# Fused adaLN block: the prologue done batch by batch, gate limits moved behind attention

## The diff under test

- Norm statistics, deviation and normalisation are done for chunks 0 and 1 and then for chunks 2 and 3. In each batch ScalarE modulates the first chunk and VectorE the second.
- The projections of chunks 0 and 3 use PSUM banks 4 to 7, those of chunks 1 and 2 use banks 0 to 3; before, all used banks 4 to 7 in turn. The encoder's products go to banks 6 and 7 (batch 0) and 2 and 3 (batch 1).
- The encoder products of batch 1 are issued behind the values of the first pair of heads, and the running sums of batch 1 stand behind them.
- The weights of values, encoder values and output are split in separate pieces and later; GpSimd's first split waits for the normalised chunks, the split of the encoder's key weights for the second projection copy.
- The four gate operations move from between the projections to VectorE's program just before `attention_low(0, 0)`.
- The second norm computes the same, with its helper functions split in smaller ones.

```diff
+        def prj_bank(c, u):
+
+            return ps[:, u + (4 if c in (0, 3) else 0), :]
+
+        def enc_bank(b, i):
+
+            return (6, 2)[b] + i
...
             sp.dma_start(tab, tables).then_inc(ld_tab, 16)
...
-            gp.tensor_tensor(wal[:, 0:V0], wst[:, 0:V0], wah[:, 0:V0], ALU.subtract).then_inc(wa_lo, 1)
+            def weights_lo(k, c0, c1):
+                gp.wait_ge(wa_hi, k)
+                gp.tensor_tensor(wal[:, c0:c1], wst[:, c0:c1], wah[:, c0:c1], ALU.subtract).then_inc(wa_lo, 1)
+
+            gp.wait_ge(xn_done, 2)
+            weights_lo(1, 0, V0)
             gp.wait_ge(ke_hi, 1)
+            gp.wait_ge(prj_hi, 2)
             gp.tensor_tensor(kel, ke32, keh, ALU.subtract).then_inc(ke_lo, 1)
+            weights_lo(2, VE0, O0)
+            weights_lo(3, V0, VE0)
             gp.wait_ge(hl_done, CH)
-            gp.wait_ge(wa_hi, 2)
-            gp.tensor_tensor(wal[:, V0:O0], wst[:, V0:O0], wah[:, V0:O0], ALU.subtract).then_inc(wa_lo, 1)
-            gp.wait_ge(wa_hi, 3)
...
             for hf in range(2):
                 gp.memset(v_at[hf][:, :, :, HD:HD + 1], 1.0)
                 gp.memset(v_at[hf][:, :, :, VW - 1:VW], 0.0).then_inc(slot_columns, 1)
...
+                b = c // 2
+                nc.scalar.activation(hTf[:, 512 * c:512 * c + 512], ps[:, 2 + c, :], ACT.Identity, bias=modT[:, 0, b:b + 1],
+                                     scale=modT[:, 1, b:b + 1]).then_inc(hTf_act, 1)
+                act.wait_ge(hTf_act, b + 1)
+
+            def hidden_hi(c):
+
+                if c % 2:
+                    act.wait_ge(hTf_done, c // 2 + 1)
+                nc.scalar.activation(hh[:, 512 * c:512 * c + 512], hTf[:, 512 * c:512 * c + 512], ACT.Copy).then_inc(hh_done, 1)
...
+            modulate(0)
             hidden_hi(0)
-            weights_hi(ld_wv, V0, O0)
-            weights_hi(ld_wo, O0, WA)
-            act.wait_ge(setup_done, 1)
+            hidden_hi(1)
+            stddev(2, slice(BT, TILES))
             def projections_hi(c):
...
-            for b in range(B):
-                projections_hi(2 * b)
-                encoder_hi(b)
-                projections_hi(2 * b + 1)
+            projections_hi(0)
+            projections_hi(1)
+            weights_hi(ld_wv, VE0, O0)
+            modulate(2)
+            hidden_hi(2)
+            hidden_hi(3)
+            weights_hi(ld_wv, V0, VE0)
+            act.wait_ge(setup_done, 1)
+            encoder_hi(0)
+            projections_hi(2)
+            weights_hi(ld_wo, O0, WA)
+            projections_hi(3)
...
+            values_hi(0, 0)
+            encoder_hi(1)
+            running_sums_hi(0)
             nc.scalar.preload_act_table(ACT.Square)
             for i, (kind, n, kk) in enumerate(SEQ):
                 if kind == "scores":
                     square(i, NU * n + kk)
...
+                if kind == "scores" and n == 0 and kk == 3:
+                    running_sums_hi(1)
...
+            tiles_of = [slice(0, BT), slice(BT, TILES)]
+            for b in range(B):
+                for t in range(BT * b, BT * (b + 1)):
+                    if t % CT == 0:
+                        v.wait_ge(ld_x[t // CT], 16)
+                    row_stats(t)
+                aggregate(range(BT * b, BT * (b + 1)), BT * b)
+                variance(tiles_of[b])
+                if b == 0:
+                    deviation(1, tiles_of[0])
+                    for c in (0, 1):
+                        normalise(c)
             v.wait_ge(mod_ps, 1)
-            nc.vector.tensor_copy(modT[:].rearrange("p m b -> p (m b)"), ps[:, 6, 0:8])
...
             link(last)
             v.sem_inc(modT_done, 1)
-            modulate(0)
+            modulate(1)
             hidden_lo(0)
-
-            v.wait_ge(setup_done, 1)
+            hidden_lo(1)
+            v.wait_ge(mod_ps, 2)
+            nc.vector.tensor_copy(gate[:].rearrange("p m d -> p (m d)"), ps[:, 1, :]).then_inc(mod_out, 1)
+            deviation(2, tiles_of[1])
+            for c in (2, 3):
+                normalise(c)
             def projections_lo(c):
                 for u in range(4):
...
@@ -829,19 +861,15 @@
                                                in1=ch[:, N * b:N * b + N], op0=ALU.mult, op1=ALU.subtract).then_inc(clo_done, 1)
             projections_lo(0)
-            link(nc.vector.tensor_scalar(gtmp, gate[:], 0.0, 2.0, ALU.is_ge, ALU.mult))
-            link(nc.vector.scalar_tensor_tensor(out=gate[:], in0=gtmp, scalar=-1.0, in1=gate[:],
-                                                op0=ALU.add, op1=ALU.mult))
-            link(nc.vector.tensor_scalar(gate[:], gate[:], 0.25, None, ALU.max))
-            nc.vector.scalar_tensor_tensor(out=gate[:], in0=gtmp, scalar=-1.0, in1=gate[:],
-                                           op0=ALU.add, op1=ALU.mult).then_inc(gates_done, 1)
+            projections_lo(1)
+            modulate(3)
+            hidden_lo(2)
+            hidden_lo(3)
+            v.wait_ge(setup_done, 1)
             encoder_lo(0)
-            projections_lo(1)
             running_sums(0)
             projections_lo(2)
-            encoder_lo(1)
             projections_lo(3)
-            running_sums(1)
...
@@ -850,8 +878,11 @@
                                         v_at[n % 2][:, :, :, 0:HD], ALU.subtract).then_inc(v_lo, 1)
             values_lo(0, 0)
+            encoder_lo(1)
+            running_sums(1)
             running_sums_lo(0)
-            v.wait_ge(wa_lo, 3)
+            v.wait_ge(wa_lo, 4)
+            v.wait_ge(scan_done, 2)
             def low(g):
...
             nc.vector.tensor_copy(id16, id32[:])
+            link(nc.vector.tensor_scalar(gtmp, gate[:], 0.0, 2.0, ALU.is_ge, ALU.mult))
+            link(nc.vector.scalar_tensor_tensor(out=gate[:], in0=gtmp, scalar=-1.0, in1=gate[:],
+                                                op0=ALU.add, op1=ALU.mult))
+            link(nc.vector.tensor_scalar(gate[:], gate[:], 0.25, None, ALU.max))
+            link(nc.vector.scalar_tensor_tensor(out=gate[:], in0=gtmp, scalar=-1.0, in1=gate[:],
+                                           op0=ALU.add, op1=ALU.mult))
             v.sem_inc(at_lo, 2)
             attention_low(0, 0)
...
+                last.then_inc(tr_done, 1)
             pe.wait_ge(ld_wm, 16)
             pe.wait_ge(silu_done, 1)
             for m, col in enumerate((0, 1, 3, 4)):
-                mm(ps[:, 6, 2 * m:2 * m + 2], wms[:, col * D:(col + 1) * D], scT[:], start=True, stop=True)
+                last = mm(ps[:, 6, 2 * m:2 * m + 2], wms[:, col * D:(col + 1) * D], scT[:], start=True, stop=True)
+            last.then_inc(mod_ps, 1)
...
+            transposes(0)
+            transposes(1)
             pe.wait_ge(scb_done, 1)
...
-            pe.wait_ge(ld_id, 16)
-            transposes(0, xn)
-
-
-            pe.wait_ge(wa_lo, 1)
-            pe.wait_ge(mod_out, 1)
...
                 pe.wait_ge(hl_done, c + 1)
                 for u in range(4):
-                    if c:
-                        pe.wait_ge(prj_out, c * 4 + (u + 1 - 4))
+                    if c == 0 and u == 2:
+                        pe.wait_ge(mod_out, 1)
+                    if c == 1 and u == 1:
+                        pe.wait_ge(mod_out, 2)
+                    if c == 2:
+                        pe.wait_ge(prj_out, 4 + u + 1)
+                    if c == 3 and u == 2:
+                        pe.wait_ge(enc_lo, 2)
                     w = Q0 + P * u
-                    three(ps[:, 4 + u, :], wah[:, w:w + P], wal[:, w:w + P], hh[:, 512 * c:512 * (c + 1)], hl[:, 512 * c:512 * (c + 1)])\
+                    three(prj_bank(c, u), wah[:, w:w + P], wal[:, w:w + P], hh[:, 512 * c:512 * (c + 1)], hl[:, 512 * c:512 * (c + 1)])\
                         .then_inc(prj_ps, 1)
...
+                pe.wait_ge(prj_out, 4 + 8 * b)
...
-            pe.wait_ge(hTf_done, 2)
-            pe.wait_ge(hTf_act, 2)
-            for b in range(B):
-                project_rows(2 * b)
-                project_encoder(b)
-                project_rows(2 * b + 1)
+            pe.wait_ge(wa_lo, 1)
+            project_rows(0)
+            project_rows(1)
+            transposes(2)
+            transposes(3)
+            project_encoder(0)
+            project_rows(2)
+            project_rows(3)
...
-            pe.wait_ge(enc_lo, 2 * B)
-            pe.wait_ge(prj_out, 16)
...
-            for i in range(LAG):
+            pe.wait_ge(wa_lo, 3)
+            pe.wait_ge(prj_out, 10)
+            issue(0)
+            project_encoder(1)
+            pe.wait_ge(enc_lo, 2 * B)
+            pe.wait_ge(prj_out, 16)
+            for i in range(1, LAG):
                 issue(i)
```

More of the change, by code:

```diff
@@ L207, in adaln_block @@
         gate = sb("gate", [P, 4, P], F32)
-        gtmp = view(43008, [4, P], F32)
+        gtmp = view(20480, [4, P], F32)
         hc = sb("hc", [P, BT], F32)
@@ L511, in _ @@
                 gp.memset(v_at[hf][:, :, :, VW - 1:VW], 0.0).then_inc(slot_columns, 1)
+            weights_lo(4, O0, WA)
```

(108 more changed lines are left out.)

7 lines of the change are left out of this document (1 added, 6 removed).

## What the kernel has to compute

```python
def taylor_exp(x):                        # FD = 16 features per head
    x2 = (x[..., :, None] * x[..., None, :]).reshape(*x.shape[:-1], FD * FD) / R2
    return jnp.concatenate([jnp.ones_like(x[..., :1]), x / RRD, x2 / RD], axis=-1)

x = L0_attn_x                             # (2, 1024, 128): 2 batches of 1024 rows
mod = (_silu(L0_c) @ L0_wmod).reshape(2, 6, 1, -1)
sa, ca, ga, sb, cb, gb = (mod[:, i] for i in range(6))
ga = (2 * (ga >= 0) - 1) * jnp.maximum(jnp.abs(ga), 0.25)     # the gates, limited
gb = (2 * (gb >= 0) - 1) * jnp.maximum(jnp.abs(gb), 0.25)
h = _layernorm(x, axis=-1) * (1 + ca) + sa
# attention: q, k (16 heads x 16), v (16 heads x 64) from h; k_enc, v_enc from the first 64 rows
A_qk  = jnp.tril(einsum(taylor_exp(q), taylor_exp(k)))        # 1024 x 1024 for each head
out   = (A_qk @ v + (taylor_exp(q) @ taylor_exp(k_enc).T) @ v_enc) * z
x = x + ga * (out @ Wout.T)
h = _layernorm(x, axis=-1) * (1 + cb) + sb
x = x + gb * mixture_of_experts(h)        # 8 experts, top 2
```

## Baseline

| | before |
|---|---|
| median of 3 runs | 549.03 us (548.94 to 549.26) |
| profiled execution | 550.55 us |
| span in its trace | 548.7 us |
| TensorE busy | 421.1 us, 77% |
| VectorE busy | 409.7 us, 75% |
| ScalarE busy | 306.1 us, 56% |
| GpSimd busy | 236.2 us, 43% |
| mean granted TensorE clock | 0.909 of 2.4 GHz |

### Profiler output for the unedited kernel

The page is one execution under the profiler, slowest core; times in us unless marked ns, Lnnn a source line. Parts: engine busy times, 40 slices in busy tenths (PEclk is TensorE's granted clock), DMA queues, the critical chain, the costliest instruction groups (busy, mean ns, idle before and its releaser), DMA issues.

```text
span 548.7 us, 19968 instructions
## 1 busy us (share of the span) xinstructions
PE 421.1 (77%) x8192; PEld 331.8 (60%) x8192; DVE 409.7 (75%) x641; ACT 306.1 (56%) x459; POOL 236.2 (43%) x234
## 2 busy tenths in 40 slices
PE   2656799999999999999969778860313999898840
PEld 2323577877788777777758667750313766666530
DVE  5797699898989899999967859989683444444417
ACT  3545777888777888888756523331301444444313
POOL 2130334533354344533433166660005677777730
PEclk9888799999999999999988979996655999999985
DMA  8001411111111111222211100000201111111225
GB/s 274 11 6 43 135 40 33 38 42 35 37 37 38 42 42 37 73 75 74 72 33 41 42 0 1 0 2 1 76 1 33 41 51 49 51 49 50 50 96 158
DMA packets 22455, 27.55 MB, mean 50 GB/s; under 512 B 6754, under 2 KB 15330, under 8 KB 22244
## 3 DMA queue, kind: packets, MB, share of 16 engines
q1 hardware_dynamic: 19812, 21.09, 13.4%
q0 software_dynamic: 2560, 5.25, 3.2%
HBM read 13.21 MB, written 4.72 MB: 33 GB/s over the span
## 4 chain that ended last, share of the span: by engine, by line
PE 41%; DVE 24%; issue 10%; ACT 8%; POOL 7%; DMA 5%; SPq 2%; POOLq 0%; DVEq 0%; ACTq 0%
PE ps L1206 7%; PE ps L1191 5%; PE ps L1207 5%; ACT arena L664 5%; PE ps L1208 5%; DVE arena L865 4%; POOL scratch_y L568 4%; PE ps L1096 3%; DMA C<-scratch_h,arena 3%; PE ps L1098 3%; PE ps L1240 3%; PE ps L1097 3%; SPq L438 2%; DVE arena L915 2%; DVE xs L928 1%
## 5 line engine op out<-in xcount | busy, mean ns | idle before, releaser
L515 POOL TENSOR_SCALAR_AFFINE_SELECT arena<-arena 128x256 f32<-128x256 f32 (+1 forms) x112 | 104.8, 954 | 170.5 <-ACT arena L664 170.3
L865 DVE TENSOR_TENSOR arena<-arena 128x1024 f16<-128x1024 f32 x128 | 160.4, 1273 | 16.7 <-POOL arena L515 10.1
L664 ACT ACTIVATE arena<-ps,sqb 128x1024 f32<-128x1024 f32 x128 | 135.4, 1113 | 20.5 <-PE ps L1227 18.2
L1206 PEld LDWEIGHTS ps<-arena 128*128 128x128 bf16 x896 | 82.5, 98 | 30.0 <-issue 24.5
L1206 PE MATMUL ps<-arena 128*128 128x65 f16 x896 | 96.2, 195 | 1.5 <-DVE arena L865 1.0
L1207 PE MATMUL ps<-arena 128*128 128x64 f16 x896 | 95.4, 196 | 0.0
L1208 PE MATMUL ps<-arena 128*128 128x65 f16 x896 | 94.7, 193 | 0.0
L719 ACT ACTIVATE arena<-ps,b1s 128x128 f32<-128x128 f32 x160 | 45.7, 368 | 80.6 <-PE ps L1098 80.5
L1208 PEld LDWEIGHTS ps<-arena 128*128 128x128 f16 x896 | 84.1, 100 | 0.0
L1207 PEld LDWEIGHTS ps<-arena 128*128 128x128 bf16 x896 | 84.1, 98 | 0.0
L557 POOL DMA_INDIRECT C<-scratch_h,arena x40 | 41.4, 1035 | 59.5 <-DVE arena L1041 47.6
(11 more groups left out here) (237 smaller groups left out, 1327.5 us busy)
## 6 DMA issues: line engine op xcount, KB each, us to landing
arena<-w_dram SPq DMA_DIRECT2D x8, 512.0 KB, 3.5
arena<-w2h SPq DMA_DIRECT2D x64, 32.0 KB, 2.3
arena<-w2l SPq DMA_DIRECT2D x64, 32.0 KB, 2.0
C<-scratch_y SPq DMA_DIRECT2D x4, 512.0 KB, 5.4
xs<-x_dram SPq DMA_DIRECT2D x4, 256.0 KB, 4.0
arena<-wvT_dram SPq DMA_DIRECT2D x1, 1024.0 KB, 8.4
arena<-w1h SPq DMA_DIRECT2D x32, 32.0 KB, 2.0
arena<-w1l SPq DMA_DIRECT2D x32, 32.0 KB, 2.0
```

The costliest lines, as they stand in the source:

```text
L515: return nc.gpsimd.affine_select(out=ap, in_=ap, compare_op=ALU.is_ge, fill=0.0, base=0, pattern=[[0, ap.shape[1]], [1, P]], channel_multi ...
L664: nc.scalar.activation(A32[g % A_BUFS], Sb[i % S_BUFS], ACT.Square, bias=sqb[:, 0:1], scale=SQ_SCALE).then_inc(sq_done, 1)
L865: nc.vector.tensor_tensor(Alo[g % A_BUFS], a, hi, ALU.subtract).then_inc(lo_done, 1)
L1206: mm(y, hi[rows, off:off + P], vv[:, 0:HD + 1], start=first and m == 0, stop=True, skip_group_check=True)
```

## Measured

The kernel now needs 1.0% less time.

| | before | after |
|---|---|---|
| median of 4 runs each | 549.14 us (548.94 to 550.41) | 543.1 us (541.96 to 544.49) |
| ratio, 95% interval | | 0.9898 (0.9874 to 0.9923) |
| span in the trace | 548.7 us | 541.2 us |

The account below looks back on a forecast made before the run. The prediction took the prologue to be bound by a chain over VectorE, ScalarE and TensorE, with no engine full. Its terms: 549.0 - 9.5 (earlier attention) + 3.2 (gates behind attention) = 542.7 us, range 539 to 546.5 us.

Parts of the forecast that it names:

- no engine is full, it is a chain: Prologue: a chain passing between VectorE, ScalarE and TensorE bounds it, no engine is full, and attention must wait for it.
- 9.5 us gained at the start: Prologue: first projection at 17 us, first low part of attention at about 48 instead of 57.38 us, gaining 9.5 us.
- the gain lasts through attention: Attention: the second pair of heads should still be loaded in time, so the 9.5 us gain should last.
- The rival with 552 us: Attention's first head pairs: loads and lower TensorE clock take back 9.5 us, gates' cost stays, 552 us; chance of slower 0.04.
- the gates cost 3.2 us behind attention: Behind attention: gates stand before the semaphore for the heads' first transposes, VectorE held up by GpSimd; 3.2 us added.

## Review

### Why the prediction held in its sum, and where its terms were off

**The main cause.** The kernel is faster, 543.1 against 549.14 us, because attention starts earlier: VectorE computes the first low float16 part of attention at 45.77 instead of 57.38 us, 11.61 us earlier. Of that, 7.13 us are waits of VectorE that went, and 4.48 us work that left. Three parts of the change account for it, each run by itself. With both batches normalised first, and all else as after, the prologue was 3.43 us longer and the kernel took 545.6 us. With the encoder products and running sum of batch 1 again ahead of the values, and the values waiting for all projections, it was 3.72 us longer, and the kernel took 547.15 us. With the gates put back into the kernel after, its prologue was 2.83 us longer (542.37 us; taken alone out of the kernel before, they shortened its prologue by 3.97 us). Undone one at a time, the three give 10.0 of the 11.6 us. The other 1.6 us are open: the two sets of banks and the later splits of the weights were not tried alone, the three parts were not undone together, and the same prologue took between 45.70 and 46.57 us in three traces. Behind attention the kernel then takes 4.73 us longer, because of the gates that now stand there.

**The step "no engine is full, it is a chain": right.** VectorE was idle for 14.56 of the 57.38 us before and for 7.43 of the 45.77 us after. The gain came from work put into its waits.

**The step "9.5 us gained at the start": right in kind, too small by 2.1 us.** The prediction summed VectorE's list to copies of the first heads' rows at 29 us, first squares at 46 and the first low part at 48; they came at 26.81, 43.58 and 45.77 us. All three are early by 2.2 to 2.4 us, so the miss lies ahead of the copies. The first projection came at 16.03 us, not at 17, which is 1.0 us of it. The other 1.2 us lie between it and the copies, where the low parts of the first two chunks follow one another without a gap from 21.91 to 26.78 us. From there on the forecast list has the right lengths.

**The step "the gain lasts through attention": right.** Attention takes 257.25 us from its first low part to z (the sum on VectorE that starts the reciprocals behind attention), 258.35 before. The second heads' copies start only 6.7 us earlier, at 44.77 instead of 51.46 us, and the clock of the attention stretch is 0.97 against 0.98. The rival with 552 us, an attention that takes all of it back, did not come.

**The step "the gates cost 3.2 us behind attention": the mechanism was right, the size wrong.** The stretch behind attention grew by 4.73 us, from 55.78 to 60.51 us. With the gates left out, or back in the prologue, it took 54.75 and 54.70 us, so in the traces they cost 5.8 us; the medians say less, 539.13 us without gates against 543.1, which is 4.0 us. The largest term is their chain ahead of the release of the first transposes of the heads; the timelines of VectorE and TensorE in the kernel after show it:

```profile
306.02 2.15 DVE L966 TENSOR_SCALAR arena<-gate 128x512 f32<-128x512 f32 x1
308.20 0.69 DVE L967 SCALAR_TENSOR_TENSOR gate<-arena,gate 128x512 f32<-128x512 f32 x1
308.93 0.43 DVE L969 TENSOR_SCALAR gate<-gate 128x512 f32<-128x512 f32 x1
309.39 0.69 DVE L970 SCALAR_TENSOR_TENSOR gate<-arena,gate 128x512 f32<-128x512 f32 x1
...
310.28 3.65 PE L1347 MATMUL ps<-id,arena 128*128 128x128 f32 x16 [6.51 <-DVEq L972]
```

The transposes start 7.26 us after z, against 3.04 us without gates, so the chain costs 4.2 us. The first operation takes 2.15 us, against 0.55 us in the kernel before, because GpSimd normalises heads from 304.11 to 307.88 us. The Trainium skill, "SBUF — State Buffer", section "SBUF: two separate sides", says that one port pair is shared by VectorE and GpSimd as an exclusive lock, held for a whole instruction, which VectorE asks for in its modes with two ports, or with two inputs in SBUF against a GpSimd operation that reads SBUF. The traces agree: the operation ends 0.3 us after GpSimd does, and in the run that released the transposes ahead of the gates, which let GpSimd's next two blocks in earlier, two more of the four took 2.02 and 2.28 instead of 0.43 and 0.69 us; it took 543.4 us, no less than the kernel after. Being held up by GpSimd is nothing new, though: in the kernel before another of the four took 2.50 us, and all four 4.17 us, against 3.96 us here.

Missing from the prediction was the clock of TensorE behind its pause. It is busy for 0.77 of 7.28 us, its granted clock goes to 0.50 (1.2 GHz), and the first 24 products of the heads take 2.6 us; without gates they ran at 1.00 (2.4 GHz) and took 1.3 us. From z to the first and second low part of the heads the gates cost 4.2 us, and to the third 5.9 us, so 1.7 us are added just there (10.38, 12.08 and 16.99 us after z, against 6.19, 7.87 and 11.11 without gates). The Trainium skill, "TensorE: Matmul & The Clock Gate", section "What's actually happening", has this clock at 1.2 GHz when the array is idle and at 2.4 GHz when it is busy; the fall in this pause agrees.

But these 1.7 us are not a fixed price of the gates. With both batches normalised first, and the gates in the same place, the same pause of 7.28 us was followed by the same products at 1.00. Z and the third low part, in that kernel and then in the kernel after:

```profile
306.51 0.62 DVE L933 SCALAR_TENSOR_TENSOR arena<-C,arena 128x256 f32<-128x256 f32 x1
321.82 1.23 DVE L943 TENSOR_TENSOR arena<-ps,arena 128x1024 f16<-128x1024 f32 x1 [1.28 <-ACT arena L720]
```

```profile
303.02 0.61 DVE L936 SCALAR_TENSOR_TENSOR arena<-C,arena 128x256 f32<-128x256 f32 x1
320.01 1.23 DVE L946 TENSOR_TENSOR arena<-ps,arena 128x1024 f16<-128x1024 f32 x1 [1.74 <-ACT arena L720]
```

It had its third low part 15.31 us after z, not 16.99, but took 44.5 us from there to the second norm, not 43.5. Its whole stretch took 59.84 us, and 59.81 us in the kernel with the encoder products ahead of the values, where the clock was back too. So by these two runs 0.7 us of the 1.7 are left at the end of the stretch, and with the clock back the gates still cost 5.1 us: 4.2 are the chain, and where the other 0.9 come from is open. The kernel before had low clock too, behind a pause of only 3.05 us: its first products ran at 0.50 from 322.7 to 325.5 us, and its third low part came 12.22 us after z, 1.1 us later than without gates. So its stretch was 1.0 us longer than without gates, and the growth is 4.73 and not 5.8 us. How much of it is the place of the gates and how much the clock that an execution happens to get, one trace of each kernel cannot tell.

**The sum.** The prediction was 542.7 us, the median is 543.1. The gain of 6.3 us that it named is near the 6.0 us measured in part by luck: two errors of opposite effect, 9.5 for 11.6 us gained and 3.2 for 4.7 us paid. By the traces 11.6 gained and 4.7 paid, with 1.1 us gained in attention and 0.5 lost in the last stretch, make 7.5 us; the medians have 6.0, as the traced execution of the kernel before was 1.4 us above its median.

**What the gates' move was worth.** Moved alone in the kernel before it made the kernel slower, 552.88 against 548.64 us. In the kernel after, the gates back in the prologue made that 2.83 us longer and the stretch behind attention 5.81 us shorter, at 542.37 us. The medians cannot tell this kernel from the one with the whole change; the traces do not show the move to have paid.

### What to carry to other kernels

Where a prologue is a chain over several engines, look for the engine whose program has work that is due later, and put that work into its waits; here this gave 3.4 us of prologue, and a hand-over in which the first values product waits only for what it needs and later copies stand behind it gave 3.7 us. Before work is moved behind a long stage, ask what waits for it there and which engine holds it up: in the traces four operations that cost 2.8 us in the prologue cost 5.1 to 5.8 us behind attention. Freeing the wait alone brought nothing here (543.4 against 543.1 us), since GpSimd then started sooner beside the same operations.

### What the runs showed of the hardware

- GpSimd beside VectorE lengthens single operations up to almost fivefold. A gate operation took 0.43 us alone and 2.02 us beside a head block of GpSimd, another 0.69 and 2.28 us; eight tiles were normalised in 2.14 us, and in 3.95 us beside the split of the encoder weights.
- The granted clock behind a pause of TensorE did not go by the length of the pause alone. Behind the same pause (busy for 0.77 of 7.28 us) the same 24 products ran at 0.50 and took 2.6 us in one trace, and at 1.00 and 1.3 us in another; the clock fell 1.7 us after z (the sum that starts the reciprocals behind attention) in the first and 4.7 us after it in the second. Behind a pause of 3.05 us they ran at 0.50 in the kernel before, and behind one of 3.04 us at 1.00 in the kernel without gates.
